# Mixture-of-experts kernel: next expert's first weight pair loaded at another point, N1 in two places, and another order of ScalarE's and VectorE's work

**Trace summary.** One profiled execution on the slowest core, in us unless ns is written; L12 is line 12 of the kernel. 1 busy time (PEld: TensorE's weight loads), 2 busy tenths in 40 slices (PEclk: granted clock), 3 DMA queues, 4 the chain that ended last, 5 costly groups with the idle time before them and its releaser, 6 DMA issues.

```text
span 592.7 us, 8710 instructions
## 1 busy us (share of the span) xinstructions
PE 573.4 (97%) x2867; PEld 479.3 (81%) x2867; DVE 442.2 (75%) x555; ACT 303.8 (51%) x413; POOL 107.1 (18%) x102
## 2 busy tenths in 40 slices
PE   9999999999999999999999999999899999999998
PEld 6788888877887878878888778878788787887776
DVE  7955388865999298883888659993888839888493
ACT  3545376426664086623764256631856327653553
POOL 0001310141203411052101512024110431104000
PEclk9999999999999999999999999999999999999999
DMA  8432863357712966339633676238663396435100
GB/s 315 158 106 90 197 198 88 107 204 185 172 42 105 279 143 164 92 119 229 194 90 106 189 191 166 56 106 264 145 157 105 106 249 166 117 106 183 67 1 0
DMA packets 39406, 85.30 MB, mean 144 GB/s; under 512 B 3409, under 2 KB 8657, under 8 KB 39394
## 3 DMA queue, kind: packets, MB, share of 16 engines
q1 hardware_dynamic: 29970, 65.98, 33.0%
q0 software_dynamic: 9280, 18.91, 17.6%
q10 hardware_dynamic: 144, 0.26, 0.1%
HBM read 85.10 MB, written 0.04 MB: 144 GB/s over the span
## 4 chain that ended last, share of the span: by engine, by line
PE 67%; DMA 15%; issue 7%; DVE 5%; ACT 4%; SPq 1%; ACTq 0%; DVEq 0%
PE psum L450 27%; DMA w_raw<-eW_pairs 15%; PE psum L453 14%; PE psum L320 8%; PE psum L322 8%; PE psum L321 8%; DVE w_lo L900 3%; ACT w_hi L692 3%; DVE h_lo L911 1%; PE psum L572 1%; PE psum L434 1%; ACT scratch L721 1%; SPq L338 0%; PE psum L550 0%; ACT scratch L770 0%
## 5 line engine op out<-in xcount | busy, mean ns | idle before, releaser
L900 DVE TENSOR_TENSOR w_lo<-w_raw,w_hi 128x1024 fp32r<-128x1024 f32 (+2 forms) x107 | 145.3, 1360 | 12.4 <-ACT w_hi L759 5.0
L320 PE MATMUL psum<-h_hi,w_hi 128*128 128x512 f32 (+1 forms) x340 | 132.2, 389 | 7.8 <-DVE w_lo L900 7.0
L321 PE MATMUL psum<-h_lo,w_hi 128*128 128x512 f32 (+1 forms) x340 | 131.6, 387 | 0.0
L322 PE MATMUL psum<-h_hi,w_lo 128*128 128x512 f32 (+1 forms) x340 | 131.6, 387 | 0.0
L450 PE MATMUL psum<-t_both,w_hi 128*128 128x512 f32 x448 | 122.6, 395 | 7.4 <-ACT scratch L721 7.4
L450 PEld LDWEIGHTS psum<-t_both,w_hi 128*128 128x128 f32 x448 | 77.0, 189 | 19.1 <-issue 8.5
L450 PE MATMUL psum<-x_both,w_hi 128*128 128x512 f32 x336 | 92.1, 395 | 0.0
L1279 POOL TENSOR_TENSOR scratch<-scratch 128x512 f32<-128x512 f32 x28 | 49.9, 1791 | 208.9 <-DVE scratch L1016 208.9
L692 ACT ACTIVATE w_hi<-w_raw 128x1536 fp32r<-128x1536 f32 x28 | 41.5, 1482 | 80.6 <-DMA w_raw<-eW_pairs 80.6
L320 PEld LDWEIGHTS psum<-h_hi,w_hi 128*128 128x128 f32 x340 | 63.9, 188 | 22.2 <-issue 8.3
L453 PEld LDWEIGHTS psum<-t_both,w_lo 128*128 128x128 f32 x448 | 68.7, 189 | 9.5
(11 more groups left out here) (95 smaller groups left out, 654.4 us busy)
## 6 DMA issues: line engine op xcount, KB each, us to landing
w_raw<-eW_pairs SPq DMA_DIRECT2D x28, 768.0 KB, 4.3
w_raw<-eW SPq DMA_DIRECT2D x40, 512.0 KB, 3.4
scratch<-eW_pairs SPq DMA_DIRECT2D x28, 256.0 KB, 4.7
w_raw<-eW_pairs SPq DMA_DIRECT2D x28, 256.0 KB, 4.7
w_raw<-eW_pairs POOLq DMA_DIRECT2D x28, 256.0 KB, 5.3
scratch<-eW_pairs POOLq DMA_DIRECT2D x28, 256.0 KB, 6.0
scratch<-gates_dram POOLq DMA_DIRECT2D x8, 512.0 KB, 5.4
w_raw<-eW_first SPq DMA_DIRECT2D x7, 512.0 KB, 6.2
```

What stands on the lines that cost most here:

```text
L320: pe.matmul(bank, weights_hi, moving_hi, start=first, stop=False)
L321: pe.matmul(bank, weights_hi, moving_lo, start=False, stop=False)
L322: return pe.matmul(bank, weights_lo, moving_hi, start=False, stop=last)
L900: dve.tensor_tensor(wide(w_lo, slots), raw, wide(w_hi, slots).bitcast(F32), ALU.subtract).then_inc(slot_ready, 1)
```

**Timings so far.**

- time, median of 3 runs: 594.58 us (593.83 to 595.05)
- profiled execution: time / span of the trace: 594.49 / 592.7 us
- TensorE matmul busy: 573.4 us, 97% of the span
- VectorE / ScalarE / GpSimd busy: 442.2 (75%) / 303.8 (51%) / 107.1 us (18%)
- granted TensorE clock: full in all slices
- DMA: 85.30 MB, mean 144 GB/s
- chain that ended last: TensorE 67%, DMA 15%, issue 7%, VectorE 5%, ScalarE 4%

**Task.**

```
h = relu(einsum('bi,eio->beo', x, eW1) + eb1)
h = relu(einsum('beh,eho->beo', h, eW2) + eb2)
expert_out = einsum('beh,eho->beo', h, eW3) + eb3
gates = softmax(einsum('bi,tie->bte', x, gW) + gb)
tin = einsum('bte,bed->btd', gates, expert_out)
th = relu(einsum('btd,tdh->bth', tin, tW1) + tb1)
th = relu(einsum('bth,tho->bto', th, tW2) + tb2)
out = sigmoid(einsum('bth,tho->bto', th, tW3) + tb3)[..., 0]
```

**Change tried.** SyncE loads the next expert's pair 0 once W2 piece 0 of this expert is split, before it loads W2 piece 3; before it was once W2 piece 1 was split, after that load. SyncE's loop over experts is unrolled. GpSimd issues the adding DMAs of the next expert's pair 0 ahead of this expert's four gated additions. N1 (the copy of P1's result) has a place of its own for even and for odd pairs, so `n1_take` waits only for the fold two pairs back, and `n2_take` waits for the fold of the pair before. ScalarE's and VectorE's lists, and `SPLIT_ORDER` with them, have another order. The buffer `warm` moves into `scratch`.

```diff
-SPLIT_ORDER = [("G1", 0), ("G2", 0), ("G3", 0), ("G1", 1), ("G4", 0), ("G2", 1), ("G3", 1), ("G4", 1),
-               ("G1", 2), ("G2", 2), ("G3", 2), ("G1", 3), ("G2", 3), ("G4", 2), ("G3", 3), ("W3",), ("G4", 3),
+SPLIT_ORDER = [("G1", 0), ("G2", 0), ("G3", 0), ("G4", 0), ("G1", 1), ("G3", 1), ("G2", 1), ("G4", 1),
+               ("G1", 2), ("G2", 2), ("G3", 2), ("G4", 2), ("G1", 3), ("G2", 3), ("G3", 3), ("G4", 3), ("W3",),
                ("W2", 0), ("W2", 1), ("W2", 2), ("W2", 3)]
...
-            with sp.Fori(1, E) as e:
-
-                sp.wait_ge(slot_ready, splits(e) - 2)
-                load_blocks(e, 0)
-                load_a22(e, 0)
+
+            sp.wait_ge(slot_ready, splits(1) - 2)
+            load_blocks(1, 0)
+            load_a22(1, 0)
+            for e in range(1, E):
+
                 sp.wait_ge(slot_ready, splits(e))
                 load_blocks(e, 1)
...
                 load_w2(e, 2)
+                if e < E - 1:
+
+                    sp.wait_ge(slot_ready, split(e, "W2", 0))
+                    load_blocks(e + 1, 0)
+                    load_a22(e + 1, 0)
                 sp.wait_ge(slot_ready, split(e, "W2", 1))
                 load_w2(e, 3)
...
             def n1_take(e, i):
                 act.wait_ge(slot_used, used(e, ("P1", i)))
-                if i > 0:
-
-                    act.wait_ge(upper_done, PAIRS * (e - 1) + i)
-                act.activation(upper[:, 0, :, :], halved(banks[N_BANK[i]]), ACT.Copy).then_inc(n1_taken, 1)
+                if i > 1:
+
+                    act.wait_ge(upper_done, PAIRS * (e - 1) + i - 1)
+                act.activation(upper[:, 2 * (i % 2), :, :], halved(banks[N_BANK[i]]), ACT.Copy).then_inc(n1_taken, 1)
...
             def n2_take(e, i):
                 act.wait_ge(slot_used, used(e, ("P6", i)))
+                if i > 0:
+
+                    act.wait_ge(upper_done, PAIRS * (e - 1) + i)
...
                 take_hidden2(e, 2)
-                g1_hi(e, 1)
                 g4_hi(e, 0)
                 n1_take(e, 0)
+                g1_hi(e, 1)
+                p5_take(e, 0)
+                g3_hi(e, 1)
+                n2_take(e, 0)
                 take_hidden2(e, 3)
-                p5_take(e, 0)
                 g2_hi(e, 1)
-                n2_take(e, 0)
-                g3_hi(e, 1)
                 n1_take(e, 1)
...
-                w3_split(e)
                 n1_take(e, 3)
                 g4_hi(e, 3)
+                w3_split(e)
+                w2_hi(e, 0)
                 p5_take(e, 3)
                 n2_take(e, 3)
                 c21_take(e, 2)
                 pair_h1(e, 2)
-                w2_hi(e, 0)
                 w2_hi(e, 1)
...
                 w3_lo(e)
                 c21_fold(e, 2)
-                g4_lo(e, 3)
+                w2_lo(e, 0)
+                pair_h1_lo(e, 2)
                 c12_sum(e, 3)
-                pair_h1_lo(e, 2)
                 upper_fold(e, 3)
                 c22_sum(e, 3)
                 gate_output(e, 0)
-                gate_output(e, 1)
                 lower_fold(e, 3)
-                w2_lo(e, 0)
-                gate_output(e, 2)
                 w2_lo(e, 1)
                 c21_fold(e, 3)
+                gate_output(e, 1)
+                pair_h1_lo(e, 3)
                 w2_lo(e, 2)
+                w2_lo(e, 3)
+                gate_output(e, 2)
                 gate_output(e, 3)
-                pair_h1_lo(e, 3)
-                w2_lo(e, 3)
...
+            sum_blocks(1, 0)
             for e in range(1, E):
-                for i in range(PAIRS):
-                    ...
+                for i in range(1, PAIRS):
+                    sum_blocks(e, i)
+                if e < E - 1:
+                    sum_blocks(e + 1, 0)
                 for o in range(OUT3):
```

More of the change, by code:

```diff
@@ L157, in moe_towers @@
         w_raw = sb("w_raw", [UNITS * UNIT])
-        scratch = sb("scratch", [2 * KX * BATCH + BATCH])
+        scratch = sb("scratch", [2 * KX * BATCH + 2 * BATCH])
         prm = sb("prm", [NSMALL])
@@ L163, in moe_towers @@
         red = sb("red", [3, BT * T])
-        warm = sb("warm", [BATCH], BF16)
         ones = sb("ones", [1])
@@ L175, in moe_towers @@
         t_raw = scratch[:, KX * BATCH:2 * KX * BATCH].rearrange("p (k b) -> p k b", k=KX)
-        upper = scratch[:, 0:4 * HALF].rearrange("p (c h b) -> p c h b", c=2, h=2)
-        lower = scratch[:, 4 * HALF:6 * HALF].rearrange("p (h b) -> p h b", h=2)
-        at_quarter = 6 * HALF
+        upper = scratch[:, 0:6 * HALF].rearrange("p (c h b) -> p c h b", c=3, h=2)
+        lower = scratch[:, 6 * HALF:8 * HALF].rearrange("p (h b) -> p h b", h=2)
+        at_quarter = 8 * HALF
         quarter = scratch[:, at_quarter:at_quarter + 4 * HALF].rearrange("p (q b) -> p q b", q=4)
@@ L190, in moe_towers @@
         turned = scratch[:, 2 * KX * BATCH:2 * KX * BATCH + BATCH]
+        warm = scratch[:, 2 * KX * BATCH + BATCH:2 * KX * BATCH + BATCH + BATCH // 2].bitcast(BF16)
         tail_out = sums
@@ L571, in _ @@
             for _ in range(WARM):
-                pe.matmul(banks[BANK_HIDDEN1[MG - 1]][:], warm[:, 0:P], warm[:], start=True, stop=True)
+                pe.matmul(banks[BANK_HIDDEN1[MG - 1]][:], warm[:, 0:P], warm, start=True, stop=True)
             first_tile()
@@ L717, in n1_take, with n2_take @@
                 act.wait_ge(slot_used, used(e, ("P1", i)))
+                if i > 1:
+                    act.wait_ge(upper_done, PAIRS * (e - 1) + i - 1)
+                act.activation(upper[:, 2 * (i % 2), :, :], halved(banks[N_BANK[i]]), ACT.Copy).then_inc(n1_taken, 1)
+            def n2_take(e, i):
+                act.wait_ge(slot_used, used(e, ("P6", i)))
                 if i > 0:
                     act.wait_ge(upper_done, PAIRS * (e - 1) + i)
-                act.activation(upper[:, 0, :, :], halved(banks[N_BANK[i]]), ACT.Copy).then_inc(n1_taken, 1)
-            def n2_take(e, i):
-                act.wait_ge(slot_used, used(e, ("P6", i)))
                 act.activation(upper[:, 1, :, :], halved(banks[N_BANK[i]]), ACT.Copy).then_inc(n2_taken, 1)
@@ L803, in _ @@
                 take_hidden2(e, 2)
-                g1_hi(e, 1)
                 g4_hi(e, 0)
                 n1_take(e, 0)
+                g1_hi(e, 1)
+                p5_take(e, 0)
+                g3_hi(e, 1)
+                n2_take(e, 0)
                 take_hidden2(e, 3)
-                p5_take(e, 0)
                 g2_hi(e, 1)
-                n2_take(e, 0)
-                g3_hi(e, 1)
                 n1_take(e, 1)
                 g4_hi(e, 1)
+                p5_take(e, 1)
                 g1_hi(e, 2)
-                p5_take(e, 1)
+                n2_take(e, 1)
                 g2_hi(e, 2)
-                n2_take(e, 1)
                 c21_take(e, 0)
@@ L821, in _ @@
                 n1_take(e, 2)
+                p5_take(e, 2)
+                g4_hi(e, 2)
                 g1_hi(e, 3)
-                p5_take(e, 2)
                 n2_take(e, 2)
+                c21_take(e, 1)
                 g2_hi(e, 3)
-                c21_take(e, 1)
-                g4_hi(e, 2)
                 pair_h1(e, 1)
                 g3_hi(e, 3)
-                w3_split(e)
                 n1_take(e, 3)
                 g4_hi(e, 3)
+                w3_split(e)
+                w2_hi(e, 0)
                 p5_take(e, 3)
@@ L836, in _ @@
                 pair_h1(e, 2)
-                w2_hi(e, 0)
                 w2_hi(e, 1)
                 c21_take(e, 3)
+                pair_h1(e, 3)
                 w2_hi(e, 2)
-                pair_h1(e, 3)
                 w2_hi(e, 3)
@@ L956, in c11_sum @@
                 dve.wait_ge(slot_used, used(e, ("P2", i)))
-                dve.tensor_tensor(upper[:, 0, :, :], halved(banks[P2_BANK[i]]), upper[:, 0, :, :],
-                                  ALU.add).then_inc(upper_summed, 1)
+                n1 = upper[:, 2 * (i % 2), :, :]
+                dve.tensor_tensor(n1, halved(banks[P2_BANK[i]]), n1, ALU.add).then_inc(upper_summed, 1)
             def c12_sum(e, i):
@@ L977, in upper_fold @@
                 dve.wait_ge(upper_summed, 2 * PAIRS * (e - 1) + 2 * i + 2)
-                dve.scalar_tensor_tensor(quarter[:, 0:4:2, :], upper[:, :, 0, :], prm_of("b1", e * K2 + i),
-                                         upper[:, :, 1, :], ALU.add, ALU.add).then_inc(upper_done, 1)
+                two, to = (upper[:, 0:2, :, :], quarter[:, 0:4:2, :]) if i % 2 == 0 else (upper[:, 1:3, :, :], quarter[:, 2::-2, :])
+                dve.scalar_tensor_tensor(to, two[:, :, 0, :], prm_of("b1", e * K2 + i), two[:, :, 1, :],
+                                         ALU.add, ALU.add).then_inc(upper_done, 1)
             def c22_sum(e, i):
@@ L1041, in split_t @@
                                   block_of(t_hi, *place).bitcast(F32), ALU.subtract).then_inc(t_ready, 1)
-            dve.memset(warm[:], 0.0).then_inc(warm_ready, 1)
+            dve.memset(warm, 0.0).then_inc(warm_ready, 1)
             dve.memset(ones[:], 1.0).then_inc(ones_ready, 1)
```

(45 more changed lines are left out.)

**After the run.** Faster: a run takes 2.7% less time than it did.

The changed kernel takes 577.88 us (median of 4 runs, 576.9 to 578.84), the kernel before 594.21 us beside it (4 runs): the ratio is 0.9728 with a 95% interval of 0.970 to 0.9756. The profiled execution has a span of 577.0 us, 15.7 us under the 592.7 us of before. TensorE is busy 569.3 us, 99% of it.

The account below looks back on a forecast made before the run. TensorE, busy 573.4 of 592.7 us, sets the time. Two waits (7.0 + 7.4 us) and about 4.4 us of slow products go, together 18.8: 594.6 - 18.8 + 7 x 0.25 = 577.6 us, range 573.5 to 586.

Parts of the forecast that it names:

- W2's first low part: Start of layer 2: stands on VectorE behind two gate outputs, so the first matmul waits 1.00 us, seven times, 7.0 us.
- the chain through the DMAs: Before pair 0: W2's second split, block load, adding DMA, late ScalarE start; feeds P6's 7.4 us wait, removed by early load.
- the place of N1's copy: ScalarE, pair 0: N1's copy stands behind three hidden tiles' work and two splits; P6 waits up to 1.78 us, six times.
- The way to slower: ScalarE or VectorE blocked, TensorE stalled over 3 us an expert; or gated additions behind unlanded blocks, some 598 us; slower 0.06.
- The gain itself: TensorE: both waits, 7.0 + 7.4 us, and about 4.4 us of slow products go, together 18.8 us.
- the slow products behind waits: TensorE: products right behind a wait take 1.65 instead of 1.40 us; their going saves about 4.4 us.
- two tight places: Pair 3's P3 and pair 1's P1: little slack left by the new order, charged 0.25 us an expert.
- P5's copy behind W2's first split: VectorE: W2's first high part, now ahead of P5's copy, leaves P3 of pair 3 about no slack.
- hidden tile 3 behind N2: Hidden tile 3, now behind N2's copy, is left some 0.3 us before P1 of pair 1.

**Why the prediction was right, and where it was not.**

**The main cause.** TensorE set the time and waited at two places of every expert: 7.0 us in 7 waits for W2's first low part at the start of layer 2, and 7.4 us in 6 waits at product P6 of pair 0. The change removed both: TensorE is busy in every microsecond of the two stretches from 145.3 to 283.6 us. Two small edits of the kernel before give the same. W2's first low part put ahead of the gate outputs, alone, took 585.6 us against 593.45 us beside it (7.85 us faster). The blocks of the next pair 0 issued 0.7 us sooner by nothing but unrolling SyncE's loop took 586.7 us against 595.39 us (8.7 us faster). The two together took 577.46 us, the changed kernel 577.88 us. So the cause is W2's low part split too late, and the next pair's blocks issued and added too late, nearly in equal parts.

**Layer 2: the price was right, the reason only in part.** The prediction said that W2's first low part stood behind two gate outputs and priced the wait and the slow matmuls behind it at 7 x 1.2 = 8.4 us; the move alone gave 7.85 (5.8 to 9.8 by its interval). But the two gate outputs ahead of it would not have made a wait by themselves. They put the split beside GpSimd's gated additions, and there it took 2.31 us instead of 1.22. In the kernel before:

```profile
324.18 2.72 POOL L1279 TENSOR_TENSOR scratch<-scratch 128x512 f32<-128x512 f32 x2 [26.16 <-DVE scratch L1016]
...
325.67 2.31 DVE L900 TENSOR_TENSOR w_lo<-w_raw,w_hi 128x1024 fp32r<-128x1024 f32 x1
```

The 1.09 us lost are more than the wait of 1.00 us. In the kernel with the old lists, the early load and the early adding DMAs, the additions came later: the split in its old place took 1.22 us at experts 1 to 6 and layer 2 did not wait for it. At expert 7 of the same kernel the additions were beside it, it took 2.31 us, and layer 2 waited 1.00 us. By the Trainium skill's page "SBUF — State Buffer", section "SBUF: two separate sides", a VectorE operation with two SBUF inputs and a GpSimd operation that reads SBUF hold a shared port pair in turn, each for a whole instruction; the trace agrees, as the split ended 1.08 us after the additions did.

**P6: the chain through the DMAs was right, and the place of N1's copy is not priced by any run.** The prediction gave both as reasons. The blocks: it said that the chain from W2's second split over load and adding DMA feeds this wait, and that the early load takes it away. In the changed kernel the first split of an expert starts 13.4 us ahead of TensorE's need, before 3.5 us, and 5.5 us already sufficed in the kernel before with SyncE's loop unrolled, with N1's copy in its old place. The place: with the copies of N1 and P5 moved ahead alone, the kernel took 593.33 us against 594.71 us. The waits at P6 of pair 0 fell from 7.4 to 0.9 us, but P6 of pair 1 waited 4.9 us in 7 waits, 1.01 us of it at expert 1, where the blocks were in time. The order itself made that wait: P5's copy, which waits for TensorE, stood ahead of the next pair's first split, VectorE's fold of pair 0 ended 3.5 us later, and N1 had one place only. So the blocks suffice to explain this half of the gain; whether the new order with two places for N1 would have taken the wait away too, with late blocks, was not run cleanly.

**The new lists and N1's second place are not where the gain comes from.** The changed kernel with load and adding DMAs put back took 583.84 us, although its SyncE loop is unrolled and its W2 piece comes early; the old lists with these two took 577.46 us. So the new lists cost some 6 us with late blocks, and with early ones they are as fast as the old (577.88 us). The trace shows where: the last two gate outputs stand behind all of W2, so the adding DMA behind the gated additions goes out 10.4 us after the load, and VectorE's second sum stands behind G1's low part, so the third split waits 1.99 us for it at each of seven experts. The new lists also need the second place: with N1 back in one place (two folds moved for it) and early blocks the time was 596.17 us, and 14 waits at P6 of pairs 1 and 3 made 14.3 us. The prediction gave the second place no term, which is right for the gain and would have been wrong for whoever left it out.

**The way to slower exists.** The prediction named gated additions behind unlanded blocks, with 598 us. The early load and early adding DMAs with the old lists (and SyncE's loop unrolled) took 623.97 us: the third gate output waited 8.01 us for GpSimd's addition, and W2's second piece, behind it on VectorE, kept layer 2 waiting 5.0 us at each of six experts, 30.1 us in all. It cost more than the 598 us: the prediction had waits of over 3 us an expert, and behind the 5.0 us ones the granted clock fell too, and TensorE was busy 11.0 us longer than in the kernel before (584.4 against 573.4 us). The change avoids it by putting the last two gate outputs behind all of W2.

**The step that failed: what is left over.** The gain itself was 18.8 us in the prediction and 18.85 us between the two traces from expert 1's first pair to the end, and the slow products behind waits, priced at 4.4 us, show as 4.1 us less busy time of TensorE (573.4 and 569.3 us). The prediction then took off 0.25 us an expert (1.75 us) for two tight places, P5's copy behind W2's first split and hidden tile 3 behind N2. Neither shows; no wait recurs. In their stead came a loss of 3.15 us once, at expert 1's first pair of the profiled execution, where GpSimd waited 5.44 us for the stored gates (2.56 us before) and P6 waited 1.88 us. The unrolled loop makes it: the wait is 4.0 to 5.4 us in all six profiles of kernels with SyncE's loop unrolled and 2.4 to 2.6 us in all five with it rolled, and the changed kernel with the loop rolled took 576.24 us, 1.6 us less between the medians, without that wait at P6. I had not looked at the loop at all, neither for what it costs nor for the 8.7 us that it gives by itself in the kernel before. That 577.6 us came so near to 577.88 us is partly luck. A cost of 1.75 us that did not come stands for one of 3.15 us that was not foreseen, which leaves the profiled execution 1.2 us above the forecast (578.84 us), and the median of the four executions lies 1.0 us under that one.

**What stays open.** How the unrolling of SyncE's loop delays two stores that GpSimd issues is not known, nor why the wait was 5.44 us in the changed kernel and 4.0 to 4.1 us in the other five. The loads that SyncE has issued by then start within 0.2 us of each other in both kernels, and the instruction queues moved the same 0.15 MB in the same 12 packets.

**What to carry to other kernels.**

When a move takes one wait away and another appears behind it, look at a turn where the data were in time before saying that the lateness has moved on: here expert 1 showed the new wait of 1.0 us as well, so the new order with one buffer made it. When an operation ahead of a wait takes longer than elsewhere by about the length of the wait, look for what ran beside it: here moving the split, or holding the additions back, took the wait away. The turn of a loop on an engine that only issues DMAs belongs in the sum when a transfer is on the path. And an early transfer may be put in front of work on an issuing engine only when nothing that the bottleneck needs stands behind that work: the same load cost 30.5 us with one order of VectorE.

**What the runs showed of the hardware.**

On SyncE, 0.65 us passed from the end of the last DMA issue of one turn of its loop (330.31) to the first of the next (330.96), against less than 0.1 us in straight code; together with the adding DMA's going out 1.4 us nearer to the load, this was worth 8.7 us over the kernel, as it stood ahead of a chain with no slack. By the Trainium skill's page "Runtime: NRT & Kernel Launch", section "Instruction fetch mechanics", a taken branch can leave the prefetched window and cost a fetch; the trace shows the time at the loop's end, but not a fetch. A VectorE subtraction of 128x1024 float32 from SBUF took 2.31 us beside GpSimd additions and 1.21 to 1.23 us without, so an item's place changes its duration too; in the kernel with the early load and the old lists the same item took 1.22 us at experts 1 to 6 and 2.31 us at expert 7. TensorE's first product behind a wait took 1.19 us for its first four matmuls instead of 1.09 us. After TensorE had stood idle for 5.01 us its products of 512 columns started 0.43 us apart until 358.41 us and 0.23 us apart after that, with a mean granted clock of 0.77 from 353 to 365 us: first the lower of its two levels (1.2 GHz), then the upper (2.4 GHz).
